# Splitting the first loads and early steps of an attention and expert kernel, and scattering its last three tiles without clears

**Profile.** One profiled execution on the slowest core, in us unless ns is written; L12 is line 12 of the kernel. 1 busy time (PEld: TensorE's weight loads), 2 busy tenths in 40 slices (PEclk: granted clock), 3 DMA queues, 4 the chain that ended last, 5 costly groups with the idle time before them and its releaser, 6 DMA issues.

```text
span 797.3 us, 18594 instructions
## 1 busy us (share of the span) xinstructions
PE 729.5 (91%) x5772; PEld 650.9 (82%) x5772; DVE 526.1 (66%) x1612; ACT 392.4 (49%) x834; POOL 542.9 (68%) x811
## 2 busy tenths in 40 slices
PE   3889999999999999987679999999999999999950
PEld 1668888898898888875348999999999999999950
DVE  3746777777777787774553432676777667678763
ACT  0145544554454444442005666666666666666630
POOL 0200577777788787888860004788888888889885
PEclk9669999999999999997799999999999999999985
DMA  9202233434443342222476656888988898998972
GB/s 287 85 2 72 80 129 127 132 128 127 134 127 114 115 131 74 80 84 83 153 257 187 205 173 199 244 258 268 275 271 270 265 270 266 273 275 266 269 212 73
DMA packets 113634, 140.28 MB, mean 176 GB/s; under 512 B 16945, under 2 KB 100405, under 8 KB 113538
## 3 DMA queue, kind: packets, MB, share of 16 engines
q1 hardware_dynamic: 90424, 84.77, 34.3%
q0 software_dynamic: 18432, 50.36, 20.7%
q10 hardware_dynamic: 4682, 3.97, 1.6%
HBM read 75.98 MB, written 63.06 MB: 174 GB/s over the span
## 4 chain that ended last, share of the span: by engine, by line
PE 79%; POOL 11%; DVE 3%; issue 2%; DMA 1%; ACTq 1%; ACT 0%; POOLq 0%; DVEq 0%
PE sc_ps L952 23%; PE bank L964 11%; PE bank L762 7%; PE sc_ps L936 6%; PE sc_ps L819 5%; POOL rows L497 4%; PE bank L750 4%; PE bank L715 3%; POOL work L527 3%; PE bank L780 3%; PE sc_ps L731 3%; PE sc_ps L830 2%; PE sc_ps L727 2%; POOL firsts L488 2%; PE sc_ps L840 1%
## 5 line engine op out<-in xcount | busy, mean ns | idle before, releaser
L952 PE MATMUL sc_ps<-work 128*128 128x128 f32 x1792 | 220.0, 276 | 1.1 <-DVE work L1412 1.1
L527 POOL DMA_INDIRECT work<-yrows,dest x192 | 189.3, 986 | 34.6 <-POOL work L488 25.5
L952 PEld LDWEIGHTS sc_ps<-work 128*128 128x128 f32 x1792 | 210.5, 193 | 1.4 <-issue 1.3
L497 POOL DMA_INDIRECT rows<-work,dest x192 | 187.8, 978 | 32.4 <-issue 27.3
L488 POOL MEMSET work<- 128x304 f32 x192 | 75.7, 395 | 77.4 <-DMA yrows<-work 76.5
L964 PE MATMUL bank<-wdn,work 128*128 x448 | 115.4, 380 | 0.1
L1367 DVE TENSOR_TENSOR work<-work,sc_ps 128x256 f32<-128x256 f32 x112 | 47.0, 420 | 102.0 <-ACT work L638 101.6
L660 ACT ACTIVATE work<-bank 128x512 f32<-128x512 f32 x112 | 66.9, 598 | 54.0 <-PE bank L964 53.8
L1393 DVE SCALAR_TENSOR_TENSOR work<-work 128x256 f32<-128x256 f32 x160 | 76.9, 481 | 13.5 <-DMA work<-yrows,dest 10.3
L964 PEld LDWEIGHTS bank<-wdn,work 128*128 128x128 f32 x448 | 76.6, 191 | 6.4 <-issue 0.5
L570 ACT ACTIVATE work<-work 128x1232 f32<-128x1232 f32 x32 | 39.4, 1230 | 80.5 <-DVE work L1087 80.5
(11 more groups left out here) (175 smaller groups left out, 1160.9 us busy)
## 6 DMA issues: line engine op xcount, KB each, us to landing
work<-rows SPq DMA_DIRECT2D x224, 128.0 KB, 3.4
yrows<-work SPq DMA_DIRECT2D x224, 128.0 KB
wgu<-in_egu SPq DMA_DIRECT2D x16, 512.0 KB, 4.0
store<-in_x SPq DMA_DIRECT2D x8, 512.0 KB, 10.1
wdn<-in_edn SPq DMA_DIRECT2D x8, 512.0 KB, 4.1
out<-work SPq DMA_DIRECT2D x32, 128.0 KB
rows<-work,dest POOLq DMA_INDIRECT x192, 2.5
work<-yrows,dest POOLq DMA_INDIRECT x192
```

The lines of the kernel that those rows point to most:

```text
L497: pool.indirect_dma_start(rows[:, :], bass.IndirectOffsetOnAxis(ap=dest[:, t, k:k + 1], axis=0), rowb[:, m, :], None).then_inc(scat[m], 16)
L527: pool.indirect_dma_start(yg[:, g % RG, :], None, yrows[0:n * P, :], bass.IndirectOffsetOnAxis(ap=dest[:, t, k:k + 1], axis=0)).then_inc(l ...
L952: last = mm(ps8[2 + m % 2][:, (2 * w + g) * P:(2 * w + g + 1) * P], wst[w][m % 2][:, k * 2 * I + g * I:k * 2 * I + (g + 1) * I], xeT[:, m ...
```

**Starting point.**

| what | value |
|---|---|
| time, median of 3 runs | 798.04 us (797.58 to 798.53) |
| profiled execution, its own time | 799.38 us |
| its span in the trace | 797.3 us |
| busy in the span: TensorE, VectorE, ScalarE, GpSimd | 729.5, 526.1, 392.4, 542.9 us |
| 0 to 41 us: TensorE, VectorE, GpSimd busy; granted clock | 23.74, 22.61, 6.20 us; 0.81 |
| 41 to 80 us | 35.72, 23.95, 1.52 us; 0.85 |
| 160 to 200 us | 40.00, 30.10, 31.83 us; 1.00 |
| 320 to 382 us | 52.78, 38.94, 54.37 us; 0.89 |
| 382 to 409 us | 20.70, 14.35, 24.00 us; 0.81 |
| 421 to 798 us | 347.29, 234.29, 264.41 us; 0.96 |

**Computes.**

```python
q, k, v = heads(layernorm(x) @ Wq.T + bq), heads(ctx @ Wk.T + bk), heads(ctx @ Wv.T + bv)   # 16 heads of 16
attn = softmax(where(mask == 0, -1e9, q @ k.T / sqrt(16)))
x = x + merge(attn @ v) @ Wo.T + bo

h = layernorm(x)
scores = sigmoid(h @ gate_weight.T)                  # 32 experts in 8 groups of 4
sfc = scores + e_score_correction_bias
masked = where(group_is_in_top4(max_of_group(sfc)), sfc, 0)
topk_idx = top_k(masked, 6)
tw = normalised(scores[topk_idx]) * 2.5
routed = sum over e of combine[:, e] * ((silu(h @ gate_e.T) * (h @ up_e.T)) @ down_e.T)
shared = (silu(h @ shared_gate.T) * (h @ shared_up.T)) @ shared_down.T
out = x + routed + shared
```

**Change tried.** The loads are counted on semaphores by who needs them (K, V, queries, output) where before one semaphore counted them all, and their order changes: the companion and K's weights come first, the gate's bias is now loaded straight to all partitions. The statistics of x fall into three parts (tiles 0 to 3, 4 to 15, 16 to 31) in place of two halves; V's rows, its chunks and blocks, the split of the output bias, the second shift and the third part move into the loop's first tiles. GpSimd takes both halves of a tile's scatters ahead of the inverse deviation, and tiles 29 to 31 scatter without the `gap` clear. The clear's dead columns move, the block table shrinks from 256 to 224 entries, and the naming of blocks stands before the loop over the shared expert's last tiles. The diff below leaves out declarations and some lines that only follow from these.

```diff
-W_LOADS = 5 + KT + 3 + 3
+PARTS = (0, 4, 16, NT)
...
+PACED = NT - 3
...
-        jrow = spare1.rearrange("p a d -> p (a d)")[:, 0:2 * P]
+        jrow = spare1.rearrange("p a d -> p (a d)")[:, 0:NTB]
+        hold = spare1.rearrange("p a d -> p (a d)")[:, NTB:2 * D]
...
-            sp.dma_start(cst[:, :], const_in[:, 0:NCONST]).then_inc(S_["ld_const"], 16)
             for k in range(KT):
                 sp.dma_start(ctxT[:, k, :].rearrange("p (b c) -> p b c", b=B),
-                             ctx_t[:, k * P:(k + 1) * P, :].rearrange("b p c -> p b c")).then_inc(S_["ld_w"], 16)
-            sp.dma_start(maskw[0:C, :], mask).then_inc(S_["ld_mask"], 16)
+                             ctx_t[:, k * P:(k + 1) * P, :].rearrange("b p c -> p b c")).then_inc(S_["ld_k"], 16)
+            sp.dma_start(cst[:, :], const_in[:, 0:NCONST]).then_inc(S_["ld_const"], 16)
             for s in range(SB):
                 sp.dma_start(store[:, s * B * D:(s + 1) * B * D].rearrange("p (b d) -> p b d", b=B),
                              x[:, s * P:(s + 1) * P, :].rearrange("b p d -> p b d")).then_inc(ld_x[s], 16)
-            sp.dma_start(jrow, const_in[:, NCONST:NCONST + 2 * P]).then_inc(S_["ld_s"], 16)
+                if s == 0:
+                    sp.dma_start(maskw[0:C, :], mask).then_inc(S_["ld_mask"], 16)
...
                 sp.wait_ge(one, 16 * TOPK * NT // 4)
+            sp.wait_ge(S_["gap"], TOPK * PACED)
...
-            for half in range(2):
-                mine = slice(half * NT // 2, (half + 1) * NT // 2)
-                need(pool, "var1_ready", half)
-                pool.tensor_tensor(rstd1[:, mine], tmp1[:, 0, mine], const("half_neg")[:, 0:NT // 2],
+            def inverse_part(i):
+                mine = slice(PARTS[i], PARTS[i + 1])
+                need(pool, "var1_ready", i)
+                pool.tensor_tensor(rstd1[:, mine], tmp1[:, 0, mine], const("half_neg")[:, 0:PARTS[i + 1] - PARTS[i]],
                                    ALU.pow).then_inc(S_["rstd1_ready"], 1)
+
+            inverse_part(0)
+            inverse_part(1)
+
+            def late_inverse(t, m, s):
+                if t == 4:
+                    inverse_part(2)
...
-                        gap(hold[:, :])
+                        if t < PACED:
+                            gap(hold)
                         pool.indirect_dma_start(rows[:, :], bass.IndirectOffsetOnAxis(ap=dest[:, t, k:k + 1], axis=0),
                                                 rowb[:, m, :], None).then_inc(scat[m], 16)
...
             def step(tile):
                 at_tile(tile, 3, scatter(0))
+                at_tile(tile, 3, scatter(1))
                 at_tile(tile, 0, inverse_std)
-                at_tile(tile, 3, scatter(1))
+                at_tile(tile, 0, late_inverse)
...
-            for dst, src in ((wk_sb, wk), (wv_sb, wv), (wq_sb, wq), (wo_sb, wo), (wg_sb, gate_w)):
-                a.dma_start(dst[:, :, :], src.rearrange("(k p) n -> p k n", p=P)).then_inc(S_["ld_w"], 16)
+            a.dma_start(wk_sb[:, :, :], wk.rearrange("(k p) n -> p k n", p=P)).then_inc(S_["ld_k"], 16)
+            a.dma_start(bias_qk[:, :], bqk).then_inc(S_["ld_k"], 16)
+            a.dma_start(wv_sb[:, :, :], wv.rearrange("(k p) n -> p k n", p=P)).then_inc(S_["ld_v"], 16)
+            a.dma_start(bv_row[0:1, :], bvo[0:1, :]).then_inc(S_["ld_v"], 16)
+            a.dma_start(wq_sb[:, :, :], wq.rearrange("(k p) n -> p k n", p=P)).then_inc(S_["ld_q"], 16)
             for i in range(3):
-                a.dma_start(bo_f[i:i + 1, :], bvo[1:2, :]).then_inc(S_["ld_w"], 16)
-            a.dma_start(bias_qk[:, :], bqk).then_inc(S_["ld_w"], 16)
-            a.dma_start(bv_row[0:1, :], bvo[0:1, :]).then_inc(S_["ld_w"], 16)
-            a.dma_start(gb_row[0:1, :], gate_b.rearrange("(a n) -> a n", a=1)).then_inc(S_["ld_w"], 16)
-
-            for b in range(B):
-                need(a, "v_ps", b)
-                a.activation(vrows[0:C, b, :], ps8[b][0:C, 0:D], ACT.Copy).then_inc(S_["vrows"], 1)
+                a.dma_start(bo_f[i:i + 1, :], bvo[1:2, :]).then_inc(S_["ld_o"], 16)
+            for dst, src in ((wo_sb, wo), (wg_sb, gate_w)):
+                a.dma_start(dst[:, :, :], src.rearrange("(k p) n -> p k n", p=P)).then_inc(S_["ld_o"], 16)
+            a.dma_start(gbias[:, :], gate_b.rearrange("(a n) -> a n", a=1).broadcast_to([P, E])).then_inc(S_["ld_o"], 16)
+
+            def ev_v(pair):
+                def stage(t, m, s):
+                    if t == 0:
+                        need(a, "v_ps", 2 * pair + 1)
+                        a.activation(vrows[0:C, 2 * pair:2 * pair + 2, :].rearrange("p b d -> p (b d)"),
+                                     bank[2 + pair][0:C, :], ACT.Copy).then_inc(S_["vrows"], 1)
+                return stage
...
-                if t % (NT // 2) == 0:
-                    need(a, "norm1_ready", t // (NT // 2))
+                if t in PARTS:
+                    need(a, "norm1_ready", PARTS.index(t))
...
+                at_tile(tile, -1, ev_v(0))
                 at_tile(tile, 1, ev_pT(2))
                 at_tile(tile, 4, gate_exp)
                 at_tile(tile, -1, ev_xT)
+                at_tile(tile, -1, ev_v(1))
...
-            pe.wait_ge(S_["ld_const"], 16)
-            pe.wait_ge(S_["ld_w"], 16 * W_LOADS)
+            pe.wait_ge(S_["ld_k"], 64)
             for h in range(2):
                 for k in range(KT):
                     last = mm(ps8[4 + h][:, 0:B * C], wk_sb[:, k, h * P:(h + 1) * P], ctxT[:, k, :],
                               start=k == 0, stop=k == KT - 1)
             last.then_inc(S_["k_ps"], 1)
             ones_row = const("ones")[0:1, :]
-            for b in range(B):
-                for k in range(KT):
-                    mm(ps8[b][0:C, 0:D], ctxT[:, k, b * C:(b + 1) * C], wv_sb[:, k, :], start=k == 0, stop=False)
-                mm(ps8[b][0:C, 0:D], ones_row[:, 0:C], bv_row[0:1, :], start=False, stop=True).then_inc(S_["v_ps"], 1)
-            mm(bank[2][:, 0:E], ones_row, gb_row[0:1, :], start=True, stop=True).then_inc(S_["gb_ps"], 1)
-            need(pe, "vrows", 0, B)
-            for c in range(NCH):
-                off, n0 = c * P % C, chunk_head(c) * DH
-                mm(vchunk[c].rearrange("p (b n) -> p b n", b=B), const("rep")[0:C, off:off + P],
-                   vrows[0:C, :, n0:n0 + 3 * DH], start=True, stop=True).then_inc(S_["vchunk_ps"], 1)
-            need(pe, "mask_ready", 0)
-            need(pe, "repb_ready", 0, 5)
-            need(pe, "gb_ready", 0)
-            pe.wait_ge(S_["kbd_ready"], 2)
-            pe.wait_ge(S_["vbd_ready"], B + NCH)
-            pe.wait_ge(S_["bo_parts"], 9)
-            need(pe, "probs_zero", 0)
+            pe.wait_ge(S_["ld_const"], 16)
+
+            def v_rows(pair):
+                def stage(t, m, s):
+                    if t:
+                        return
+                    if pair == 0:
+                        pe.wait_ge(S_["ld_v"], 32)
+                    for b in (2 * pair, 2 * pair + 1):
+                        to = bank[2 + pair][0:C, b % 2 * D:(b % 2 + 1) * D]
+                        for k in range(KT):
+                            mm(to, ctxT[:, k, b * C:(b + 1) * C], wv_sb[:, k, :], start=k == 0, stop=False)
+                        mm(to, ones_row[:, 0:C], bv_row[0:1, :], start=False, stop=True).then_inc(S_["v_ps"], 1)
+                return stage
+
+            def v_chunks(t, m, s):
+                if t:
+                    return
+                need(pe, "vrows", 0, 2)
+                for c in range(NCH):
+                    off, n0 = c * P % C, chunk_head(c) * DH
+                    if c >= 6:
+                        pe.wait_ge(S_["vbd_ready"], B + c // 2 * 2 - 4)
+                    mm(vchunk[c].rearrange("p (b n) -> p b n", b=B), const("rep")[0:C, off:off + P],
+                       vrows[0:C, :, n0:n0 + 3 * DH], start=True, stop=True).then_inc(S_["vchunk_ps"], 1)
...
             def tr_x(t, m, s):
                 need(pe, "xn", t)
+                if t == 0:
+                    pe.wait_ge(S_["kbd_ready"], 2)
...
             def qk(t, m, s):
                 need(pe, "qT", t)
+                if t == 0:
+                    need(pe, "mask_ready", 0)
+                    need(pe, "repb_ready", 0, 5)
...
                         need(pe, "probs", t)
+                        if t == 0:
+                            need(pe, "probs_zero", 0)
+                            pe.wait_ge(S_["vbd_ready"], B + NCH)
...
             def o_proj(t, m, s):
                 need(pe, "oT", t)
+                if t == 0:
+                    pe.wait_ge(S_["bo_parts"], 9)
+                    pe.wait_ge(S_["ld_o"], 96)
...
             def step(tile):
                 at_tile(tile, 4, gate)
                 at_tile(tile, 0, qk)
+                at_tile(tile, -1, v_rows(0))
                 at_tile(tile, -1, tr_x)
+                at_tile(tile, -1, v_rows(1))
                 at_tile(tile, 2, tr_o)
                 at_tile(tile, 1, tr_p(0))
```

(94 more changed lines are left out.)

**Outcome.** The kernel now needs 0.73% more time.

The changed kernel takes 804.14 us (median of 10 runs, 801.75 to 806.35) against 798.04 us before (10 runs): a ratio of 1.0073, 95% interval 1.0055 to 1.009. It is slower, where 783.5 us had been forecast. The profiled execution's span grew from 797.3 to 801.9 us.

A forecast was written before the change was run, and what follows sets the result against it. The prediction took a fully busy TensorE to bound the loop and a chain through VectorE and TensorE its end. From 798 us it took 10 (start) and 4.4 (end), giving 783.5 us, between 774 and 792 us.

The forecast's parts named there:

- The start: Before tile 0's probabilities are transposed: earlier K and statistics moved off the path, less V and bias work, save net 10 us.
- the projection of K: At the start, K's projection begins after three kinds of load instead of all companion loads, an estimated 3 us earlier.
- bias steps: Nine small steps on VectorE in the first tile, the only new work there, costing about 2 us by estimate.
- Sixteen statistics fall into tiles 3 to 6, where VectorE has room: In the loop's tiles 3 to 6, VectorE takes sixteen deferred statistics of 0.33 us each in its spare room.
- What the start saves should travel through the loop: TensorE was busy 40.00 of 40 us from 160 to 200 us, so the start's net 10 us should carry through.
- The passage to the expert stage: After the loop, block naming (2.93 us) and the table's sums (1.46 us) leave the VectorE and TensorE chain: 4.4 us.
- The scatters without clears: At the loop's end, 18 scatters at about 0.97 us follow the last inverse, ending near 400 us; alone saves little.
- The way to a slower kernel that the prediction named: V work gates tile 0, earlier naming stalls VectorE on the table, denser scatters delay row loads: 803 us; slower's chance 0.06.

**Why the prediction was wrong.**

**The main cause.** The change is slower because GpSimd's power for tiles 16 to 31 was put into the loop, in front of the six scatters and the inverse deviation of tile 5. GpSimd waited 3.76 us there for a variance that VectorE computes only at the end of its step, and the power took 2.95 us. A step has only 1.04 to 1.08 us of slack on GpSimd, and with the inverse now behind both halves of the scatters, all of the delay went on to the inverse. Tile 5 lost 5.66 us and tile 6 another 1.40 us, 7.06 us in all. The 5.66 us stand in two further traces whose loop was the same (steps of 16.25 and 16.23 us); the 1.40 us do not (10.45 and 10.53 us), so they belong to this one execution. With this power alone left out, the kernel took 797.79 us instead of 804.14 us, and the two steps took 21.13 us, as before the change. With nothing left out, but the inverse back between the two halves of the scatters, it took 799.45 us, and with the power one tile later 799.32 us. The prediction had this cost at nothing; its sum, 798 - 10 - 4.4 = 783.6 us (stated as 783.5), has only savings in it.

GpSimd runs its program in order, and the trace shows it: the variance of tile 5 was ready at 108.46 us, and its inverse came at 114.22 us, right behind the sixth scatter. The Trainium skill's page "TensorE: Matmul & The Clock Gate", section "Architectural detail: the array is 16× 32×32, not 1× 128×128", states that GpSimd's cores take their queue strictly first in, first out; the trace agrees.

**The start: right, and somewhat smaller.** The prediction gave the earlier start of tile 0 a saving of 10 us, 3 us of it for the projection of K and 2 us lost to bias steps. Tile 0's probabilities were transposed 7.41 us earlier and its inverse deviation came 7.98 us earlier. K began 8.26 us earlier rather than 3. In return V's 20 chunk products still took 6.41 us ahead of tile 0's transposes, and the bias steps took 3.5 us of VectorE (38.56 to 42.08 us) rather than 2.

**"Sixteen statistics fall into tiles 3 to 6, where VectorE has room": wrong.** VectorE is idle for about a quarter of the loop, but its program is in order. Each group of four statistics of the third part stands at the end of a step, ahead of the next step's maximum and shift. The first of them in VectorE's timeline of the loop:

```profile
67.90 1.39 DVE L1029 BATCH_NORM_STATS2 firsts<-store 128x6 f32<-128x256 f32 x4
```

From 56 to 130 us TensorE waited for nothing in the kernel before; in the changed kernel it waited 1.3 us in these steps for rows of VectorE and ScalarE. The steps from tile 0 to tile 4 grew from 38.43 to 42.22 us; with statistics, variance and power of the third part all left out they took 38.42 us again, and the kernel took 791.79 us (0.9914 of before).

**"What the start saves should travel through the loop": wrong as the prediction put it.** A saving travels only if nothing in the loop takes it back, and the diff itself put the deferred work into the loop. With all of the third part left out the lead was 7.08 us at tile 0 and 6.96 us at the last inverse, so the rule itself holds here. The prediction priced VectorE's share by its mean load and did not price GpSimd's share at all. The diff shows what made GpSimd wait: its power stands right behind tile 4's inverse, and VectorE, which handles tile 4's variance in its step 7, computes the third part's variance only at the end of that step.

**The passage to the expert stage: right that the chain shortens, wrong that this shortens the passage.** The prediction took 4.4 us off for naming the blocks earlier. VectorE's part did come about 2.5 us earlier against the last inverse: the copy of the first expert's weights began at 422.62 - 385.32 = 37.30 us behind it, against 421.35 - 381.57 = 39.78 us before. But the row loads also wait for the padding rows, which ScalarE stores between its tanhs; the prediction had counted these stores only as cover for VectorE. The last of them was issued at 416.24 us and landed 3.66 us later, and the first expert matmul came 40.63 us behind the inverse instead of 40.35 us. With six of these stores given to SyncE it came after 36.55 us and the kernel took 799.11 us: the forecast gain of 4.4 us was there (3.8 us against before), behind a wait that the prediction did not price. The Trainium skill's page "DMA: Bandwidth & Descriptors", section "Rules for kernel authors", says that spreading transfers over engines saves only the issuing sequencer's time; this run agrees: ScalarE was rid of issues (one batch of six had taken 4.62 us), and a store took about as long from issue to landing (median 3.0 us against 3.1 us in the changed kernel).

**The scatters without clears: right that they alone save little.** With the clears put back ahead of the last three tiles, the kernel took the same 804.14 us. The prediction had them follow each other every 0.97 us and end about 18 us behind the last inverse; they came every 1.26 us and ended 23.3 us behind it.

**The way to a slower kernel that the prediction named: near in time by luck.** It gave 803 us, with V's work ahead of tile 0, VectorE stalled on the table's trip through memory, and the rows' loads held up by denser scatters. The first two showed (6.41 us of V's products, 2.40 us of VectorE's waiting for the table), yet tile 0 and VectorE's part of the passage came earlier than before; and with the clears back the time did not change. The loss came from the deferred third part instead.

**The sum as measured**, at the first expert matmul of the two profiled executions: -7.98 (start), +3.79 (VectorE's statistics, tiles 0 to 4), +5.66 (GpSimd's third part), +1.40 (tile 6, in this execution), +0.88 (tiles 7 to 31, nearly all at tile 28), +0.28 (passage) = +4.03 us (425.95 against 421.92 us). The remaining 0.6 us of the span's 4.6 us arise in the expert stage. At tile 28 VectorE's variance came late while the granted clock read 0.74 from 340 to 350 us (0.83 before). With the power alone left out this step still took 10.56 us; with the statistics out as well it took 9.57 us, as before the change (9.53). By what way work of the first tiles reaches tile 28 stays open.

**What to carry to other kernels.**

Work that is deferred out of a start-up goes into some engine's ordered program; price it there as what it holds up, not as a share of idle time, and check for each piece that its input exists when its turn comes and that the slack of a step (here 1.04 us) covers it. Of two waits that end close to each other, shortening one shows nothing until the other moves: list all that the next stage waits for, the rarely seen ones (padding rows here) too.

**What the runs showed of the hardware.**

- Scatters without the clear between them did not follow each other at their own length of 0.96 us but every 1.26 us, with 0.30 us of issue; with the clear it was 1.49 us. A clear of 0.35 us cost only 0.23 us.
- The power on GpSimd grows with its columns: 0.57 us for one, 1.05 for 4, 2.28 for 12 and 2.95 us for 16.
- A short idle of TensorE can cost more than itself. In the changed kernel TensorE waited 2.73 and 1.21 us around the late tile 5, the granted clock fell to 0.81 and 0.85, and sixteen products that take 1.95 us in the kernel before took 3.78 us, nearly twice as long, as at the lower of its two levels (1.2 instead of 2.4 GHz). With the power one tile later, waits of 1.1 us were followed by a clock of 0.66 in ten microseconds and a step of 13.66 instead of 10.58 us. It is not the same each time: after the same two waits the clock from 118 to 128 us read 0.75 in the changed kernel's trace, but 0.91 with the clears back and 0.96 with the six stores moved, where the step to tile 6 took 10.45 and 10.53 us instead of 11.98 us. The products in TensorE's timeline before:

```profile
117.05 1.95 PE L819 MATMUL sc_ps<-store,wsgu 128*128 128x128 f32 x16
```

  The rows below, of the changed kernel, are TensorE's busy time (second column after the stretch's length), that of the other engines, the granted clock and the DMA share.

```profile
100.00:110.00 10.00, 10.00 (x93) 8.91 (x92) 7.21 (x33) 4.51 (x12) 7.18 (x8) 1.00 0.25 80
110.00:120.00 10.00, 6.06 (x35) 5.25 (x34) 4.99 (x17) 1.64 (x4) 8.81 (x15) 0.81 0.24 86
120.00:130.00 10.00, 10.00 (x81) 8.79 (x80) 6.26 (x29) 4.74 (x12) 6.85 (x11) 0.85 0.42 112
```
